# Attention tiles regrouped for heads 4 to 11: two heads with both query tiles each, instead of four heads with one query tile

**Profile.** How to read it: one execution, slowest core, us unless ns; L and a number is a source line. 1 busy time by engine, 2 the same in 40 slices (tenths; PEclk the granted TensorE clock), 3 DMA queues, 4 the chain that set the end, 5 groups by cost and what they waited for, 6 DMA issues and landing times. The chain is left out here.

```text
span 367.5 us, 6336 instructions; the slowest of 8 cores (359.7 to 367.5 us)
## 1 busy us (share of the span) xinstructions
PE 317.7 (86%) x2282; PEld 220.2 (60%) x2282; DVE 282.8 (77%) x537; ACT 224.7 (61%) x354; POOL 181.6 (49%) x241
## 2 busy tenths in 40 slices
PE   0589999799999998999999988779688788898975
PEld 0456787577787776777767633246465565673432
DVE  1979987178647568599998787999998999965871
ACT  1664547525665465564554522699899899975930
POOL 2664774345644344565645232777576786232200
PEclk9999999989999999999999999999999999999998
DMA  7989703126444561227256769859799595100001
GB/s 208 335 298 233 219 0 113 33 85 184 126 140 125 172 195 66 80 74 245 71 188 211 269 181 286 213 104 197 274 245 272 225 260 151 59 2 0 2 1 57
DMA packets 19507, 56.94 MB, mean 155 GB/s; under 512 B 2578, under 2 KB 3346, under 8 KB 18452
## 3 DMA queue, kind: packets, MB, share of 16 engines
q1 hardware_dynamic: 19184, 56.01, 51.5%
q10 hardware_dynamic: 292, 0.53, 0.5%
HBM read 55.88 MB, written 0.66 MB: 154 GB/s over the span
## 5 line engine op out<-in xcount | busy, mean ns | idle before, releaser
L956 POOL TENSOR_TENSOR f_ffn_low<-f_ffn,f_w_high 128x512 fp32r<-128x512 f32 x32 | 49.0, 1530 | 65.5 <-ACT f_w_high L1130 65.5
L443 DVE CUSTOM_DVE_ANT_0 d_scores<-d_ps,key_scales_bcast 128x1024 f32<-128x1024 f32 x64 | 75.6, 1218 | 4.2 <-DMA key_scales_bcast<-s_sk_late 3.4
L372 ACT ACTIVATE d_steps<-d_scores,d_bias,query_scales 128x2048 uint16<-128x2048 f32 x32 | 67.2, 2099 | 6.1 <-POOL d_bias L326 6.0
L597 PE MATMUL d_ps<-key_stepsT,query_stepsT 128*128 128x512 bf16 x128 | 38.6, 383 | 11.4 <-DVE d_max L443 10.4
L617 PE MATMUL d_pp<-identb,d_steps 128*128 128x128 bf16 x512 | 35.3, 219 | 6.5 <-DVE d_stepsT L467 5.7
L617 PEld LDWEIGHTS d_pp<-identb,d_steps 128*128 128x128 bf16 x512 | 29.2, 97 | 9.6 <-DVE d_stepsT L467 6.9
L956 POOL TENSOR_TENSOR f_ctx_split_v<-ctxT,f_ctx_split_v 128x512 fp32r<-128x512 f32 x16 | 22.0, 1379 | 17.9 <-ACT f_ctx_split_v L1130 17.9
L627 PEld LDWEIGHTS d_po<-value_steps,d_stepsT 128*128 128x128 f16 x512 | 20.6, 96 | 14.0 <-DVE d_stepsT L467 2.9
L1270 ACT ACTIVATE f_gelu<-f_ph,f_bias 128x256 f32<-128x256 f32 x16 | 7.6, 474 | 33.9 <-PE f_ph L1671 33.9
L365 ACT COPY d_stepsT<-d_pp 128x512 uint32<-128x512 uint32 x41 | 22.8, 589 | 8.3 <-PE d_pp L617 8.2
L1578 PE MATMUL f_kp<-f_wk_low_high,f_ctx_split 128*128 128x512 f32 x64 | 26.5, 414 | 0.0
(11 more groups left out here) (298 smaller groups left out, 819.9 us busy)
## 6 DMA issues: line engine op xcount, KB each, us to landing
key_scales_bcast<-s_sk_early SPq DMA_DIRECT2D x16, 768.0 KB, 9.4
f_ffn<-in_ffn SPq DMA_DIRECT2D x16, 640.0 KB, 5.4
values_and_weights<-in_w1T SPq DMA_DIRECT2D x8, 512.0 KB, 6.0
values_and_weights<-in_w2T SPq DMA_DIRECT2D x8, 512.0 KB, 7.5
key_scales_bcast<-s_sk_late SPq DMA_DIRECT2D x16, 256.0 KB, 10.0
weight_blocks<-in_w2T SPq DMA_DIRECT2D x4, 1024.0 KB, 13.2
ctxT<-in_ctxT SPq DMA_DIRECT2D x3, 1024.0 KB, 12.2
ctxT<-in_w1T SPq DMA_DIRECT2D x2, 1024.0 KB, 7.1
```

What stands on the lines that cost most here:

```text
L372: act.activation(PI[:, j, :], S[:, j, :], ACT.Exp, bias=nb[:, w, j:j + 1], scale=c["sq"][:, w % QT, HG * (w // QT) + j:HG * (w // QT) + j ...
L443: dve.tensor_tensor_reduce(S[:, j, h * HALF:(h + 1) * HALF], PS[:, u % 2, :], SK[:, SLOT_OF[head % RING], h * HALF:(h + 1) * HALF], 1.0, - ...
L597: last = pe.matmul(PS[:, h, q * 512:(q + 1) * 512], Q[:, w % QT, w // QT, j, :], K[:, w // QT, at:at + 512], start=True, stop=True)
L956: return eng.tensor_tensor(out.bitcast(F32R), x, y, ALU.subtract)
```

**Starting point.**

| what | value |
|---|---|
| time, median of 3 runs | 370.82 us (368.91 to 382.42) |
| the profiled execution's own time | 369.22 us |
| its span, slowest core (core 3) | 367.5 us |
| spans of cores 0 to 7 | 364.1, 365.6, 361.9, 367.5, 360.7, 366.8, 359.7, 363.9 us |
| first and last start of the scaling of scores, L443 (VectorE), core 3 | 228.4 and 320.1 us |
| that operation: times run, busy, mean | 64, 75.6 us, 1218 ns |
| copy of transposed steps by ScalarE, L365 | 41, 22.8 us, 589 ns |
| exponential, L372 (ScalarE) | 32, 67.2 us, 2099 ns |
| DMA share in 251 to 263 and 274 to 286 us | 0.99 and 1.00 |
| DMA share in 263 to 274 and 286 to 298 us | 0.75 and 0.74 |

**Computes.**

```python
def _L1_xattn_ref(_layernorm(x), ctx, Wq, bq, Wkv, bkv, Wp, bp):
    q = (x @ Wq + bq).reshape(1, B * N, H, hd)          # H = 16, hd = 32, B * N = 2048
    kv = (cond @ Wkv + bkv).reshape(1, -1, 2, H, hd)
    ...
    q = _fq_sym(q * scale, axis=-1)
    k = _fq_sym(k, axis=-1)
    v = _fq_sym(v, axis=2)
    attn = softmax(einsum('bhqd,bhkd->bhqk', q, k))
    attn = _fq_unsigned(attn, axis=-1)
    out = einsum('bhqk,bhkd->bhqd', attn, v)
    return out @ Wp + bp
# then x = x + attention, and a feed-forward layer whose weights are rounded to -1, 0, 1
```

**Modification.**

`unit_of(w, j)` gives head and query tile of a unit. Tiles 0, 1, 6 and 7 stay as they were. Tiles 2 to 5 now take two heads each, in the order head, query tile: (4,0) (4,1) (5,0) (5,1), then heads 6 and 7, 8 and 9, 10 and 11. `FREE_AT` holds for each head the count of scaled halves after its last unit, and SyncE waits for it before it overwrites a slot. SyncE requests weight block 6 after the key scales of head 10 (before: right behind block 5), and block 7 after those of head 12, as before, since heads 11 and 12 follow block 6. The step that writes a tile's output has another access pattern in tiles 2 to 5, with as many elements.

```diff
+        def unit_of(w, j):
+            if QT <= w < NW - QT:
+                return 2 * w + j // 2, j % 2
+            return HG * (w // QT) + j, w % QT
+
+        FREE_AT = {}
+        for w in range(NW):
+            for j in range(HG):
+                FREE_AT[unit_of(w, j)[0]] = w * U + 2 * j + 2
...
             def slot_free(head):
-                g, j = (head - RING) // HG, (head - RING) % HG
-                sp.wait_ge(mx_s, (g * QT + QT - 1) * U + 2 * j + 2)
+                sp.wait_ge(mx_s, FREE_AT[head - RING])
...
             load_keys(5, 6, 7, 8)
             load_w(5)
+            load_keys(9, 10)
             load_w(6)
-            load_keys(9, 10, 11, 12)
+            load_keys(11, 12)
             load_w(7)
             load_keys(13, 14, 15)
...
             def exp(w, j):
+                head, t = unit_of(w, j)
...
-                               scale=c["sq"][:, w % QT, HG * (w // QT) + j:HG * (w // QT) + j + 1],
+                               scale=c["sq"][:, t, head:head + 1],
...
             def maxima(w, u):
                 j, h = u // 2, u % 2
-                head = HG * (w // QT) + j
+                head = unit_of(w, j)[0]
...
             def output(w):
                 st.settle()
                 dve.wait_ge(pt_s, w * U + U)
-                dve.tensor_tensor(blocks(O[:, w % QT, w // QT * P:(w // QT + 1) * P], HD), PO[:, w % 2, :, :],
-                                  bcast(rr[:, w % 2, :], HD), ALU.mult).then_inc(o_s, 1)
+                if QT <= w < NW - QT:
+                    to = O[:, :, 2 * w * HD:2 * (w + 1) * HD].rearrange("p t (h n) -> p t h n", n=HD)
+                    of = PO[:, w % 2, :, :].rearrange("p (h t) n -> p t h n", t=QT)
+                    scale = rr[:, w % 2, :].rearrange("p (h t) -> p t h", t=QT).unsqueeze(3).to_broadcast([P, QT, QT, HD])
+                    dve.tensor_tensor(to, of, scale, ALU.mult).then_inc(o_s, 1)
+                else:
+                    ...
...
             def scores(w, u):
+                head, t = unit_of(w, j)
...
-                    last = pe.matmul(PS[...], Q[:, w % QT, w // QT, j, :], K[:, w // QT, at:at + 512], ...)
+                    last = pe.matmul(PS[...], Q[:, t, head // HG, head % HG, :], K[:, head // HG, at:at + 512], ...)
```

More of the change, by code:

```diff
@@ L322, in on_gpsimd @@
                 for j in range(HG):
-                    head = HG * (w // QT) + j
+                    head, t = unit_of(w, j)
                     pool.wait_ge(mx_s, w * U + 2 * j + 2)
-                    q.then(pool.tensor_scalar(ms[:, w, j:j + 1], mx[:, w, j, 0:1], mx[:, w, j, 1:2], nsq[:, w % QT, head:head + 1], ALU.max, ALU.mult))
+                    q.then(pool.tensor_scalar(ms[:, w, j:j + 1], mx[:, w, j, 0:1], mx[:, w, j, 1:2], nsq[:, t, head:head + 1], ALU.max, ALU.mult))
                     pool.tensor_scalar(nb[:, w, j:j + 1], ms[:, w, j:j + 1], LN255, None, ALU.add).then_inc(nb_s, 1)
@@ L459, in output @@
                 dve.wait_ge(pt_s, w * U + U)
-                dve.tensor_tensor(blocks(O[:, w % QT, w // QT * P:(w // QT + 1) * P], HD), PO[:, w % 2, :, :],
-                                  bcast(rr[:, w % 2, :], HD), ALU.mult).then_inc(o_s, 1)
+                if QT <= w < NW - QT:
[4 more added lines that the diff above has]
+                else:
+                    dve.tensor_tensor(blocks(O[:, w % QT, w // QT * P:(w // QT + 1) * P], HD), PO[:, w % 2, :, :],
+                                      bcast(rr[:, w % 2, :], HD), ALU.mult).then_inc(o_s, 1)
             def copy_out(w, u):
@@ L594, in scores @@
                     pe.wait_ge(mx_s, w * U + u - 1)
+                head, t = unit_of(w, j)
                 for q in range(2):
                     at = h * HALF + q * 512
-                    last = pe.matmul(PS[:, h, q * 512:(q + 1) * 512], Q[:, w % QT, w // QT, j, :], K[:, w // QT, at:at + 512],
+                    last = pe.matmul(PS[:, h, q * 512:(q + 1) * 512], Q[:, t, head // HG, head % HG, :], K[:, head // HG, at:at + 512],
                                      start=True, stop=True)
@@ L624, in products @@
                     pe.wait_ge(o_s, w)
+                at = unit_of(w, j)[0]
                 for t in range(8):
-                    at = HG * (w // QT) + j
                     last = pe.matmul(PO[:, w % 2, j, :], PT[:, u, t * P:(t + 1) * P].bitcast(F16), V[:, 8 * h + t, HD * at:HD * (at + 1)],
```

**Outcome.** New time over old: 0.9883, so faster.

The changed kernel took 365.41 us (median of 4 runs, 365.33 to 365.98). Its ratio to the kernel before is 0.9883, with a 95% interval of 0.9836 to 0.993: 1.2% faster, less than 2%, and clear of the noise. The profiled execution took 365.33 us (before: 369.22), and its slowest core, now core 7, spans 363.6 us (before: core 3, 367.5). The other cores span 359.0 to 362.6 us.

The account below looks back on a forecast made before the run. The prediction took VectorE to bound attention from 228 to 321 us, with waits for key scales as its only sizeable idle time. It forecast 370.8 - 3.5 = 367.3 us, range 364.5 to 370.0.

Parts of the forecast that it names:

- The base, 370.8 us: Time of the whole kernel before the change, from which the forecast subtracted the slowest core's gain of 3.5 us.
- The slowest core gains 3.5 us: Whole kernel: core 3 would go from 367.5 to about 363.6 us, core 5 from 366.8 to about 364.0.
- 3.87 us on core 3 from tiles 2 and 4: Attention on core 3: key-scale waits and what they upset cost 1.78 us in tile 2 plus 2.09 in tile 4.
- VectorE sets the pace, and its idle time is what can be gained: Attention, 228 to 321 us: VectorE almost never idles; its only sizeable idle time is key-scale waits, 3.4 us on core 3.
- The halved rate of new heads is the reason: Tiles 2 to 5: new heads wanted at half the rate, work unchanged; head 6 wanted some 5 us after it lands.
- Heads 12 to 15 are asked for one to two tiles before tile 6: Key-scale requests late in attention: those of heads 12 to 15 would be made one to two tiles before tile 6.
- The attention's gain stays in the total: After attention: what follows hangs on its end, so the gain stays, 3.5 us for the slowest core.
- The weight block that lands late: Attention: block late behind key scales stalls GpSimd, then ScalarE and VectorE a few us; 374 us; over 2% slower given 0.03.

**Why the prediction was right in its mechanism, and wrong in two terms of its sum.**

The main cause of the result is that VectorE no longer waits for the key scales of newly wanted heads. The order of units does it. With the new order of units alone the ratio was 0.9906 (0.9876 to 0.9936), against 0.9883 (0.9836 to 0.993) for the whole change; with the new order of requests alone, tile 4 waited on all 8 cores and the two runs lay 0.7% above the kernel before; and with the old order of both, but only a quarter of the key scales transferred, the same 78.3 us from tile 0 to tile 7 came back on every core.

The forecast was 370.8 - 3.5 = 367.3 us, and 365.4 us was measured. Both terms of this sum were mis-sized, the base by 1.6 us and the gain of the slowest core by 0.4 us.

- **The base, 370.8 us: wrong, and most of the miss.** It is the median of three times that lie 13.5 us apart (368.91, 370.82 and 382.42 us), while the 3.5 us were read from an execution that took 369.22 us. Later, 14 times of the kernel before had a median of 369.07 us. From the execution that was read, 369.2 - 3.5 = 365.7 us would have met the 365.4 us. Set against 369.2 us, the 367.3 us that was forecast is a gain of only 0.5%, where 1.2% was measured.
- **The slowest core gains 3.5 us: too small, since core 5 was priced by its waits alone.** The prediction took core 5 for the slowest after the change, at 366.8 - 2.8 = 364.0 us, 2.8 us being its waits for key scales. From tile 0 to tile 7 that core took 82.23 us before and takes 78.29 now, 3.94 us less. Its tiles 2 and 4 had lost 0.5 us beyond the waits, and tile 5 another 0.64 us with no wait for a DMA in it, while TensorE's clock was at half, as told below.
- **3.87 us on core 3 from tiles 2 and 4: right, a little small.** From tile 0 to tile 7 that core took 82.33 us and takes 78.31 now, 4.02 us less; the missing 0.17 us came from tile 6, which had taken 11.38 us.
- **The 3.9 us between the two profiles are in part luck.** The slowest core was core 3 before and core 7 after. Attention gave 4.03 us, and the last matmuls, at half clock on core 3 and at full clock on core 7, another 1.57 us; but core 7 began attention 1.70 us later than core 3 had: 4.03 + 1.57 - 1.70 = 3.9 us. The last two have nothing to do with the change as far as is known, and happen to cancel.
- **VectorE sets the pace, and its idle time is what can be gained: right.** After the change every core takes 11.21 us for each of tiles 2 to 6, just what tile 3 took before.
- **The halved rate of new heads is the reason: right, with a part left out.** Before, tiles 2 and 4 wanted a head of 1.05 MB every 11.21 / 4 = 2.8 us, which is 374 GB/s, and the profile shows 276 and 305 GB/s there with the DMA share at 0.99 and 1.01. The ring of five slots bridged some of that, not all. Now a head is wanted every 5.6 us, 187 GB/s, and a weight block about once a tile adds 94. The prediction left the blocks out of the cause. With a quarter of the blocks transferred the waits fell from 2.0 to 0.7 us a core, and the ratio was 0.9956. The Trainium skill (HBM Reference, Specifications (TRN2)) gives each core about 358 GB/s when both cores of a pair stream. Over whole tiles with the DMA busy for 0.95 or more the traces show 264 to 316 GB/s, which is below that figure; in a stretch of 2 us (core 0 before, 280 to 282 us) it was 393, which is above.
- **Heads 12 to 15 are asked for one to two tiles before tile 6: wrong for head 15.** It takes the slot of head 10, free in the middle of tile 5. On core 7 it was requested at 290.83 us, 6.3 us before tile 6 began at 297.15. No core of the changed kernel waited for it. With the new order of units and the old order of requests one core did, for 0.56 us.
- **The attention's gain stays in the total: right.** From the start of tile 7 to the end a core took 55.2 to 55.3 us before and after, apart from two cores before that ran their last matmuls at half clock.
- **The weight block that lands late: did not come.** GpSimd's busy time per tile is unchanged (7.58 us in tiles 2 to 4), and on no core did ScalarE or VectorE stand for one of its biases in tiles 2 to 5.

Why does the slowest core gain more than the mean? Attention shrank by 2.5 us on the mean of the cores (80.76 - 78.30) and by 4.0 on core 3. In the kernel before, the four cores that began attention at 228.15 us or later all waited in tile 2, and the four that began by 226.51 us did not. With the requests alone reordered, the same split came back: cores that began at 228.12 or later waited, the others not. So the waits hit cores that were late already, and the metric is the slowest core. Why late cores wait in tile 2 was not tested.

A wait for key scales also cost more than itself in cores 0 and 5, through TensorE's clock. Core 0 of the kernel before waited 1.77 us in tile 4, and its tile 5 took 12.24 us instead of 11.21. Rows of its timeline on VectorE and TensorE:

```profile
280.51 1.22 DVE L443 CUSTOM_DVE_ANT_0 d_scores<-d_ps,key_scales_bcast 128x1024 f32<-128x1024 f32 x1 [1.77 <-DMA key_scales_bcast<-s_sk_late]
...
281.66 0.69 DVE L467 COPY d_stepsT<-d_pp 128x512 uint32<-128x512 uint32 x1
...
282.40 0.62 PE L617 MATMUL d_pp<-identb,d_steps 128*128 128x128 bf16 x8 [2.35 <-DVE d_stepsT L467]
...
284.52 1.87 PE L617 MATMUL d_pp<-identb,d_steps 128*128 128x128 bf16 x16
...
286.18 1.06 PE L597 MATMUL d_ps<-key_stepsT,query_stepsT 128*128 128x512 bf16 x2
...
287.28 0.59 PE L597 MATMUL d_ps<-key_stepsT,query_stepsT 128*128 128x512 bf16 x2
...
287.38 1.23 DVE L443 CUSTOM_DVE_ANT_0 d_scores<-d_ps,key_scales_bcast 128x1024 f32<-128x1024 f32 x1 [0.94 <-issue]
...
287.91 1.05 PE L617 MATMUL d_pp<-identb,d_steps 128*128 128x128 bf16 x16
```

The copy that frees a bank for TensorE stands behind the scaling in VectorE's queue, so TensorE stood for 2.35 us. Then its granted clock fell to half: 16 transposes took 1.87 us instead of 1.05, two score matmuls 1.06 instead of 0.59. The scores were ready only at 287.24 us, and VectorE, with 0.94 us of idle time that names no releaser, went on at 287.38. Core 2 of the same execution waited longer for the same head and kept its clock:

| core | wait in tile 4 | TensorE idle behind it | granted clock in 282 to 284, 284 to 286, 286 to 288 us | tile 5 |
|---|---|---|---|---|
| 0 | 1.77 us | 2.35 us | 0.92, 0.50, 0.72 | 12.24 us |
| 2 | 2.11 us | 2.69 us | 1.00, 1.00, 1.00 | 11.21 us |

The same split runs through all 16 cores of the two kernels that wait on every core in tile 4, the one before and the one with the requests alone reordered. On 8 of them the clock fell to 0.50 behind that wait, and their tile 5 took 11.85 to 12.54 us; on the other 8 it stayed at 1.00, and tile 5 took 11.21 or 11.22. What decides whether the clock falls stays open, since core 2 stood longer than core 0. In the changed kernel the clock is 1.00 from 226 to 308 us on all 8 cores.

**What to carry to other kernels.**

When a ring of buffers feeds an in-order engine, compare the rate at which the order of work asks for new buffers with what the DMA delivers in that stretch, tile by tile: stretches with a full DMA beside stretches with room say that the order, not the volume, is at fault. Putting both uses of a buffer side by side halves the peak demand without moving a byte less. Take a small gain off the time of the very execution that it was read from. Price each core that may end up the slowest by how much its tiles lengthened, and not by its waits alone: a wait can cost TensorE its clock, and the time comes in the next tile.

**What the runs showed of the hardware.**

The last 16 matmuls of the program run at either of two speeds. The row of core 3 before, and of core 7 after:

```profile
359.05 5.18 PE L708 MATMUL d_po<-ctxT,e_h_stepsT 128*128 128x512 bf16 x16 [0.88 <-DVE e_h_stepsT L258]
```

```profile
356.72 3.61 PE L727 MATMUL d_po<-ctxT,e_h_stepsT 128*128 128x512 bf16 x16 [0.88 <-DVE e_h_stepsT L269]
```

The slow one costs 5.18 - 3.61 = 1.57 us. Windows of three microseconds around it on core 3:

```profile
353.00:356.00 3.00, 2.60 (x13) 0.98 (x10) 2.20 (x10) 0.00 (x0) 0.74 (x2) 1.00 0.01 3
356.00:359.00 3.00, 1.19 (x16) 0.91 (x16) 2.81 (x5) 1.01 (x1) 0.00 (x0) 0.97 0.00 1
359.00:362.00 3.00, 2.95 (x8) 1.02 (x9) 0.00 (x0) 0.00 (x0) 0.00 (x0) 0.50 0.23 87
```

The granted clock is 0.50 there, 1.2 GHz instead of 2.4, after a window in which TensorE was busy for 1.19 of 3.00 us. The Trainium skill (TensorE: Matmul & The Clock Gate, What's actually happening) gives the array these two clocks and says that the chip chooses by how busy it was of late, and the two levels here agree. What was not expected is that it differs between cores whose rows ahead of it are alike: the gaps of 1.38 and 0.88 us ahead of the last 16 matmuls are the same on core 7, which kept the full clock. Over the six profiles, 7 of 48 cores lost the clock there, two in the kernel before, none in the changed kernel, and one in the run with the new units alone. Nothing ties it to the change, and a comparison of two profiles' slowest cores carries up to 1.6 us of it.
